# Two K=1 bias matmuls of each pair of a graph network leave TensorE; VectorE adds the biases

## What was changed

The two matmuls with `b_app_row` and the two with `b1_row` of each pair are gone. The prologue spreads b_app and b1 over all partitions by one more matmul, and ScalarE copies them into `bcast`. VectorE adds b_app in the operation that multiplies by the inverse degree. b1 is added to Q instead of P (only their sum is used), in a VectorE operation of its own ahead of the split; `q_split` now counts four steps for each pair, and the addition waits for the split of the pair before.

```diff
-        bcast = sb("bcast", [P, 4, D])
+        bcast = sb("bcast", [P, 6, D])
...
                 nc.tensor.matmul(ps4[1][:, 0:3 * D], ones[0:1, :], rows[0:1, 3 * D:6 * D], start=True, stop=True)
+                nc.tensor.matmul(ps4[2][:, D:3 * D], ones[0:1, :], rows[0:1, D:3 * D], start=True, stop=True)
...
+                nc.scalar.copy(bcast[:, 4:6, :].rearrange("p a b -> p (a b)"), ps4[2][:, D:3 * D])
                 nc.scalar.copy(b2_col[:, :], ps4[2][:, 0:1])
...
-                nc.tensor.matmul(app, turned[:, PN + BN * v:PN + BN * (v + 1)], wcT, start=True, stop=False)
-                nc.tensor.matmul(app, ones[0:1, 0:BN], b_app_row, start=False, stop=True)
+                nc.tensor.matmul(app, turned[:, PN + BN * v:PN + BN * (v + 1)], wcT, start=True, stop=True)
...
-                last = nc.vector.tensor_scalar(z[:, v, :], hs[:, v, :], deg_inv[:, v:v + 1], None, ALU.mult)
+                last = nc.vector.scalar_tensor_tensor(z[:, v, :], hs[:, v, :], deg_inv[:, v:v + 1], b_app_bc, ALU.mult, ALU.add)
...
-                nc.tensor.matmul(ps4[3][0:BN, cols], x1_v, w1_sb[:, 0:D], start=True, stop=False)
-                last = nc.tensor.matmul(ps4[3][0:BN, cols], ones[0:1, 0:BN], b1_row, start=False, stop=True)
+                last = nc.tensor.matmul(ps4[3][0:BN, cols], x1_v, w1_sb[:, 0:D], start=True, stop=True)
...
                 dve.wait_ge(q_out, DMA * t)
-            nc.vector.tensor_copy(hi, q).then_inc(q_split, 1)
-            dve.wait_ge(q_split, 3 * t + 1)
-            nc.vector.tensor_tensor(q_rest[:, :, :], q, hi, ALU.subtract).then_inc(q_split, 1)
-            dve.wait_ge(q_split, 3 * t + 2)
+                dve.wait_ge(parts, t)
+            nc.vector.tensor_tensor(q_rest[:, :, :], q, b1_bc.unsqueeze(1).to_broadcast([BN, 2, D]), ALU.add).then_inc(q_split, 1)
+            dve.wait_ge(q_split, 4 * t + 1)
+            nc.vector.tensor_copy(hi, q_rest[:, :, :]).then_inc(q_split, 1)
+            dve.wait_ge(q_split, 4 * t + 2)
+            nc.vector.tensor_tensor(q_rest[:, :, :], q_rest[:, :, :], hi, ALU.subtract).then_inc(q_split, 1)
+            dve.wait_ge(q_split, 4 * t + 3)
             nc.vector.tensor_copy(mid, q_rest[:, :, :]).then_inc(q_split, 1)
-            dve.wait_ge(q_split, 3 * t + 3)
+            dve.wait_ge(q_split, 4 * t + 4)
             nc.vector.tensor_tensor(lo, q_rest[:, :, :], mid, ALU.subtract).then_inc(parts, 1)
```

More of the change, by code:

```diff
@@ L313, in build @@
         waT, wbT, wcT, wdT = (wT[:, k, :] for k in range(4))
-        b_msg_row, b_app_row, b1_row = (rows[0:1, k * D:(k + 1) * D] for k in range(3))
-        w2_bc, gamma_bc, beta_bc = bcast[:, 0, :], bcast[0:BN, 1, :], bcast[0:BN, 2:4, :]
+        b_msg_row = rows[0:1, 0:D]
+        w2_bc, gamma_bc, beta_bc, b_app_bc, b1_bc = bcast[:, 0, :], bcast[0:BN, 1, :], bcast[0:BN, 2:4, :], bcast[0:BN, 4, :], bcast[0:BN, 5, :]
         def wait_apart(eng, semaphore, value):
```

## What the kernel has to compute

```python
# layer 0
msg = concat(x[src], edge_attr) @ W_msg.T + b_msg
h_neigh = segment_sum(msg, dst) / max(deg, 1)
x1 = layernorm(x + relu(concat(x, h_neigh) @ W_app.T + b_app))
# layer 1
h = relu(concat(x1[src], x1[dst]) @ W1 + b1)
w = sigmoid(h @ W2 + b2)
attended = x1 + segment_sum(w * x1[src], dst)
out = layernorm(x1 + layernorm(attended) * gamma + beta)
```

## Where the time went without the edit

| | |
|---|---|
| time, median of 3 runs | 2179.3 us |
| the profiled execution's own time | 2176.93 us |
| its span | 2175.2 us |
| PE (TensorE matmul) busy | 1548.7 us, 71% |
| DVE (VectorE) busy | 1145.0 us, 53% |
| ACT (ScalarE) busy | 135.2 us, 6% |
| POOL (GpSimd) busy | 1592.1 us, 73% |
| chain that ended last | POOL 45%, PE 22%, issue 18%, DMA 10% |

### Profiler output for the unedited kernel

One profiled execution on the slowest core, in us unless ns is written; L12 is line 12 of the kernel. 1 busy time (PEld: TensorE's weight loads), 2 busy tenths in 40 slices (PEclk: granted clock), 3 DMA queues, 4 the chain that ended last, 5 costly groups with the idle time before them and its releaser, 6 DMA issues.

```text
span 2175.2 us, 39965 instructions
## 1 busy us (share of the span) xinstructions
PE 1548.7 (71%) x11036; PEld 1393.2 (64%) x11036; DVE 1145.0 (53%) x5822; ACT 135.2 (6%) x347; POOL 1592.1 (73%) x1672
## 2 busy tenths in 40 slices
PE   3877786787677678767757667767676776766774
PEld 3766675676566567666646666666666666666664
DVE  3434444435335344344235576676666666666665
ACT  3000000000000000000100000000000000000000
POOL 6777777777777777777277777777777777777772
PEclk9888778769879887788678888888888888888887
DMA  4434444434334434434155555555555555555551
GB/s 122 134 114 123 119 112 126 116 111 131 112 111 132 121 112 130 112 111 116 55 141 143 147 146 147 147 147 146 145 149 146 145 148 145 146 144 147 145 141 49
DMA packets 190044, 279.28 MB, mean 128 GB/s; under 512 B 78061, under 2 KB 123268, under 8 KB 190005
## 3 DMA queue, kind: packets, MB, share of 16 engines
q0 software_dynamic: 66560, 163.68, 27.2%
q1 hardware_dynamic: 103752, 100.66, 15.9%
q10 hardware_dynamic: 19693, 14.48, 2.3%
HBM read 263.98 MB, written 14.69 MB: 128 GB/s over the span
## 4 chain that ended last, share of the span: by engine, by line
POOL 45%; PE 22%; issue 18%; DMA 10%; DVE 1%; POOLq 0%; ACT 0%; DVEq 0%; ACTq 0%
POOL ring L207 28%; POOL ring L836 17%; PE ps L927 8%; DMA ring<-table,src_slot 7%; PE ps L929 4%; PE ps_agg L707 4%; PE ps_agg L940 3%; DMA ring<-in_x_dram,src_slot 2%; PE ps L393 0%; PE ps L394 0%; PE ps L475 0%; PE ps L424 0%; PE ps L474 0%; PE ps_hs L408 0%; PE ps_hs L412 0%
## 5 line engine op out<-in xcount | busy, mean ns | idle before, releaser
L836 POOL DMA_INDIRECT ring<-table,src_slot x832 | 796.8, 958 | 289.0 <-issue 245.0
L207 POOL DMA_INDIRECT ring<-in_x_dram,src_slot x832 | 794.4, 955 | 258.0 <-issue 253.1
L927 PE MATMUL ps<-ring,ident 128*128 128x128 f32 x1664 | 481.7, 381 | 291.6 <-DMA ring<-table,src_slot 272.7
L707 PE MATMUL ps_agg<-S,ring 128*128 128x128 f32 x3328 | 517.1, 324 | 224.2 <-DMA ring<-in_x_dram,src_slot 215.9
L707 PEld LDWEIGHTS ps_agg<-S,ring 128*128 128x128 f32 x3328 | 489.1, 235 | 248.3 <-DMA ring<-in_x_dram,src_slot 227.6
L927 PEld LDWEIGHTS ps<-ring,ident 128*128 128x128 f32 x1664 | 343.0, 255 | 308.9 <-issue 200.0
L929 PE MATMUL ps<-q_win,ST 128*128 128x128 bf16 x2496 | 345.5, 260 | 0.0
L591 DVE SCALAR_TENSOR_TENSOR act_out<-ps,bcast 128x128 f32<-128x128 f32 x832 | 190.1, 287 | 259.6 <-PE ps L929 259.2
L929 PEld LDWEIGHTS ps<-q_win,ST 128*128 128x128 bf16 x2496 | 268.0, 122 | 28.5
L570 DVE TENSOR_TENSOR acc_x<-acc_x,ps_agg 128x128 f32 x208 | 60.0, 288 | 348.8 <-PE ps_agg L707 237.5
L893 DVE TENSOR_SCALAR S<-iota_w,rel,weight 128x128 f32<-128x128 f32 x832 | 223.1, 361 | 6.4 <-ACT weight L597 4.9
(11 more groups left out here) (113 smaller groups left out, 1017.2 us busy)
## 6 DMA issues: line engine op xcount, KB each, us to landing
ring<-in_edge_attr_dram SPq DMA_DIRECT2D x103, 512.0 KB, 3.4
rel_bc<-rel_rows SPq DMA_DIRECT2D x104, 256.0 KB, 3.5
ring<-in_x_dram,src_slot POOLq DMA_INDIRECT x832
ring<-table,src_slot POOLq DMA_INDIRECT x832
q_win<-q_parts SPq DMA_DIRECT2D x104, 96.0 KB
table<-tab_blk ACTq DMA_DIRECT2D x26, 242.0 KB
q_parts<-q_blk ACTq DMA_DIRECT2D x26, 181.5 KB
src_slot<-in_src_dram SPq DMA_DIRECT2D x206, 4.0 KB, 1.6
```

Of the source, the lines that this page charges most:

```text
L207: nc.gpsimd.indirect_dma_start(out=ring[:, u, j * D:(j + 1) * D], out_offset=None, in_=x, in_offset=bass.IndirectOffsetOnAxis(ap=src_slot[ ...
L707: last = nc.tensor.matmul(ps_agg[u % 2][:, at:at + W], ring[:, u, lhs_at + j * D:lhs_at + (j + 1) * D], S[:, u, j, :], start=j == 0, stop= ...
L836: nc.gpsimd.indirect_dma_start(out=ring[:, u, 2 * j * D:2 * (j + 1) * D], out_offset=None, in_=table, in_offset=bass.IndirectOffsetOnAxis( ...
L927: nc.tensor.matmul(cols, ident[:, :], ring[:, u, (2 * j + 1) * D:(2 * j + 2) * D], start=True, stop=False)
```

## Measured

The kernel needs nearly the same time, 0.36% less.

The kernel became faster: 2169.44 us (median of 19 runs, 2166.65 to 2175.02) against 2178.37 us for the kernel before in the same rounds (19 runs, 2171.18 to 2181.93). The ratio is 0.9964, with a 95% interval of 0.9955 to 0.9972; by the ratio that is 7.8 us less (6.1 to 9.8 us; the two medians lie 8.9 us apart). The forecast was 4.8 us less: 5.0 us off, 0.2 us on.

A forecast was written before the change was run, and what follows sets the result against it. The prediction took GpSimd's successive gathers to pace both layers, with only the seam between them exposing TensorE. It summed 2179.3 - 5.0 + 0.2 to 2174.5 us, expected between 2171.5 and 2178 us.

The forecast's parts named there:

- Where the gain lies: Some 24 of 26 pairs: change hidden beside gathers; seam between layers not hidden, as TensorE works off the last two pairs serially.
- What the bias matmuls cost: Last two pairs, in the seam: bias matmuls busy 2.5 us (b_app) and 3.1 us (b1); 5.0 us off in all.
- What comes in: VectorE and prologue: z operations 0 to 0.1 us more, Q addition 425 ns off the first gathers' path; 0.2 us on.
- The range: Whole kernel: between 2171.5 and 2178 us; chances 0.58 faster by over 0.2%, 0.37 within 0.2%, 0.05 slower.

## Afterwards

### Why the prediction was wrong in size

The change made the kernel 7.8 us faster by the ratio of the runs (2169.44 us against 2178.37 us), where 4.8 us had been forecast: 5.0 us off for the bias matmuls, 0.2 us on for what comes in. The time lay below the forecast's range.

**Main cause.** Bias matmuls with one row of contraction, alternating with products of 128 rows, stand on the serial stretch between the layers (the seam), from the last gathers of layer 0 to the first gather of layer 1, where no gather hides TensorE's work. They cost more there than their own busy time. With the bias on VectorE in the last two of 26 pairs alone, the kernel took 2166.29 us, the whole gain; with it in all pairs but these two, 2177.45 us, no gain. And with the same number of bias matmuls kept, but given 128 rows each, it took 2168.16 us, again the whole gain. So what was removed was not chiefly matmuls, but changes between one row and 128 rows, and with them a lower granted clock.

**Where the gain lies: right.** The forecast said that both layers wait for GpSimd's gathers, that what leaves TensorE in 24 pairs is hidden, and that the seam is not. The two kernels with the change in one part of the pairs showed just that.

**What the bias matmuls cost: the step that failed.** "I take 5.0 us in all" was the bias matmuls' own share of the chain of waits (the chain that ended last in the profile). The share was read rightly (5.06 us), but taken as the price of removal it was too small: 7.8 us were measured. It fell short in two ways:

- It counted only the removed instructions, as if those beside them kept their length. At the full granted clock a product of 128 rows starts 0.41 us ahead of the next matmul when that has one row, and 0.22 us ahead of it when that has 128. In the last product P of the seam (x1 times the first half of W1, which takes b1), at a granted clock of 0.50 in both profiles, four matmuls took 2.84 us before and two took 1.00 us after: 1.84 us less, where the two bias matmuls had 1.43 us of their own. Over the three stretches of the seam with bias matmuls it was 8.2 us less for 5.06 us, but there the clock differs too.
- It took the granted clock as given. From 2 to 6 us behind the first product with x of a pair, where the sums of whole groups follow, it was at the full level throughout in 13 of 24 places before the change, and in all 24 after it, with 128 rows too. In the seam's profile it was 0.60 on average before and 0.77 after, and a stretch of group sums from which nothing was removed fell from 6.56 to 3.57 us. The clock's effect is shown in the count of places and in this stretch; its share of the median's 7.8 us was not measured by itself and stays open. An attempt to raise the clock of the seam by useless matmuls in TensorE's waits, with all biases kept, gave a ratio of 0.9992 (0.9984 to 1.0001), which doesn't tell, since most of the first wait stayed empty. Two single executions, at mean clocks of 0.81 and 0.83, had seams of 44.24 us with one-row and 40.08 us with 128-row bias matmuls, so by estimate some 4 us are the rows' without the clock.

**What comes in: right.** The two VectorE operations that now add b_app took 0.62 us before and after. The addition into Q took 425 ns, which for the last pair lies off the chain of waits. For the pair before, the chain after the change lists it, but VectorE still waited 0.38 us for TensorE's sums behind that split, so it set no pace there. The kernel with the last two pairs left in the old way carries the prologue's new matmul and copy, and its ratio was 1.0001 (0.9992 to 1.0011).

**The range.** It ended at 2171.5 us, which is 7.8 us below the 2179.3 us that the forecast started from. So its lower end was as far off as the gain by the ratio, but no term of the forecast gives that distance. The time lay 2.1 us below it; 0.9 us of this is the start, since over 19 runs the kernel before took 2178.37 us and not 2179.3 us.

### What to carry to other kernels

Before pricing a small matmul by its own rows in the profile, look at the starts of its neighbours: a matmul with few rows of contraction between matmuls of many can nearly double the distance between all of them. If it can't leave TensorE, giving it as many rows as its neighbours can be worth as much as removing it; here it gave the same 0.9964. And only the stretch where TensorE sets the pace pays: the same removal in 24 pairs beside a gather-bound loop brought nothing that shows (ratio 1.0001).

### What the runs showed of the hardware

- A change between matmuls of 1 and 128 rows (float32, 128 columns) costs 0.41 us from start to start in place of 0.22 us at the full granted clock. At the lower one it is 0.71 us in the kernel before (1043.14 to 1043.85 and on) and 0.43 us with 128 rows throughout (1073.94 to 1074.37 in that kernel). Two one-row matmuls in a row took 0.63 us together at the full clock. In the stream of 128 rows a weight load begins 0.11 us ahead of its matmul, in the alternating one 0.01 us.
- TensorE can be busy without a break and stay at the lower clock: in the kernel before, from 1043.14 us on, through alternating bias matmuls and then a whole group's sums of 128 rows, the granted clock was 0.50 until 1058.00 us, with TensorE busy for all 14.86 us. In all four profiles of a kernel without the alternation at this place those sums took 2.05 us, against 3.78 us here; with one-row matmuls at the place they took 3.78 us in three profiles and 2.05 us in one, that with useless matmuls in the waits.
- Executions of one kernel differ by several us (2171 to 2182 us before). The seam's clock is probably one source: the profiled execution with useless matmuls in the waits, the fastest of that kernel (2169.17 us, when its median was 2176.05), had the seam of 44.24 us; no profile shows the seam of a slower one of the same kernel. Layer 1 is another: from its first gather to the end it took 1084.9 us in the execution with the last two pairs changed and 1092.2 us in that with the one-row matmuls side by side, though no line of it differs.
